# Second attention of a four-layer kernel: split of the maxima on GpSimd, projection and low half in the order of steps, first batch on VectorE

## The chip, the cores and the metric

One core of one Trainium2 chip runs the whole program in one launch. The metric is device time in microseconds (us), the median of several runs. The profile is one further execution of the same program, recorded instruction by instruction. Engines: PE is TensorE (PEld its weight loads), DVE is VectorE, ACT is ScalarE, POOL is GpSimd, SP is SyncE, which issues DMAs.

## What is computed

Four layers over x of 16 x 256 x 128 floats, each added to x after a layer norm: a masked attention, a mixture of 8 experts (each token takes 2 of them), a second attention with 16 heads of 8, and a feed-forward layer. The change is within the second attention:

```python
def _mha(x, Wq, bq, Wk, bk, Wv, bv, Wo, bo):
    q = jnp.einsum('bse,hde->bhsd', x, Wq) + bq[None, :, None, :]
    k = jnp.einsum('bse,hde->bhsd', x, Wk) + bk[None, :, None, :]
    v = jnp.einsum('bse,hde->bhsd', x, Wv) + bv[None, :, None, :]
    scores = jnp.einsum('bhsd,bhtd->bhst', q, k) / jnp.sqrt(jnp.asarray(D, x.dtype))
    w = jax.nn.softmax(scores, axis=-1)
    o = jnp.einsum('bhst,bhtd->bhsd', w, v)
    ...
    return o @ Wo.T + bo
x = x + _L0_ffn_ref(_layernorm(x, axis=-1), ...)
x = x + _L1_attn_ref(_layernorm(x, axis=-1), ...)
```

## The kernel before

The second attention (`attention1`) takes one batch of 256 positions at a time, as two tiles of 128 partitions. It is a software pipeline written out by hand: every engine runs a loop over b from -4 to 16 and, within it, over 16 steps s (one per head), and each piece of work sits at a fixed step. Engines run their instructions in order and meet only through semaphores, so the place of a piece in an engine's list decides what stands behind it when it waits.

What happens in an iteration b, by step:

- For batch b, `score` at every step: two matmuls of the head's keys against its queries into one of two PSUM banks; ScalarE's `exp` turns the bank into `prob`. The score of step n waits for the exp of step n - 2, whose bank it takes. `weigh` at steps 5, 9, 13 and, of the next iteration, 1: sixteen matmuls that weigh the values of four heads. ScalarE's `output` takes their result at steps 6, 10, 14 and 2.
- For batches b + 1 and b + 2, `maximum` at every step, nine heads ahead (`AHEAD`): the same product the other way round into one of three PSUM banks (`work`), of which VectorE takes the row maxima (`stat`). The head's scores later have the maximum subtracted within the matmul, so all 16 maxima of a batch are split into two halves of 16 bits (`split_maxima`, VectorE, after step 6), transposed on TensorE (`transpose_maxima`, step 9), copied by ScalarE and put into the operands by a DMA before score 0 of the next iteration.
- For batch b + 3: the layer norm's `moments` on VectorE (step 1), reciprocal root and `norm` on GpSimd, `transpose_x` on TensorE (step 8), its high half on ScalarE and its low half (`low_x`) on VectorE, `project_v` (step 11), `project_qk` (step 12), then `high_qk` on ScalarE, `low_qk` on VectorE and six DMAs on SP into the operands `qk`, the first of them (`fresh`) a reset of the rows that hold maxima.
- For batch b - 1: `turn_output` at steps 4 and 7 (four 128 x 128 transposes in float32 each), VectorE's `normalise` after each, `turn_back` (step 10), `turned_output` on ScalarE, `project_out` (step 13), `residual` on VectorE (step 14). They all use one PSUM bank, `tail`.
- For batch b + 4, GpSimd fetches the two experts' rows of each token with four indirect DMAs, weighs them and adds them to x (`add_experts`); it also adds the bias of the output (`add_bo`).

The three `work` banks are a ring over three kinds of work: transposed x, maxima, and the product of `project_qk`. A filling of the ring waits until the filling three before it is emptied by VectorE. VectorE's list in an iteration is: maxima of all steps, with the moments after maximum 1, the two normalisations after 4 and 7, the split after 6, `low_x` ahead of maximum 8, `low_qk` after maximum 12 and the residual after 14.

## Time and profile before

| | us |
|---|---|
| median of 3 runs | 1159.7 (1159.67 to 1160.62) |
| the profiled execution | 1165.17 |
| its span, first to last instruction | 1163.5 |
| second attention within the span | about 788 to 1087 |

In the profile a timeline row gives the start, the duration, the engine, the line of the kernel and what is written from what. An idle time in brackets names what ended it. A float32 matmul appears as more than one row instruction; the counts of the groups show how many. A duration of TensorE includes a tail that overlaps the next instruction, so its pace is read from start to start.

### The profile page before, as it was taken

What the parts mean: (1) busy time and instruction counts of PE and PEld (TensorE: products, weight loads), DVE (VectorE), ACT (ScalarE), POOL (GpSimd) and SP (SyncE); (2) the same over time, 40 slices, a digit from 0 to 9 for tenths busy, and PEclk for the clock granted to TensorE, in tenths of its full rate; (3) what the DMA queues carried; (4) which work ended last, traced back from release to release, by engine and by line L of the source; (5) the groups of instructions that cost most, each with busy time, mean ns of one, the idle gap of its engine ahead of it and who ended that gap; (6) DMA issues with size and microseconds to landing.
All of it is one profiled execution on the core that took longest, in us unless ns stands there. A gap on an engine that the chain in (4) does not pass through costs nothing. (4 is left out here: it accounts for less than half of the span.)

```text
span 1163.5 us, 26336 instructions
## 1 busy us (share of the span) xinstructions
PE 955.1 (82%) x9024; PEld 691.7 (59%) x9024; DVE 828.4 (71%) x1931; ACT 690.2 (59%) x1320; POOL 501.9 (43%) x608
## 2 busy tenths in 40 slices
PE   4889998999999898974169988881898888888487
PEld 3677887878878787864036655660344444443265
DVE  5676678788888788745157777751879999983495
ACT  3675666766766566630056676650357777777385
POOL 4353454747474646454510001117756666610132
PEclk9798999999999999986579999995569999999599
DMA  8332322221121221110223322111111111110012
GB/s 183 76 84 69 81 74 52 52 45 50 44 55 42 57 45 52 39 35 21 61 80 115 100 74 77 50 46 37 50 35 45 50 50 50 50 32 3 0 28 46
DMA packets 104561, 65.09 MB, mean 56 GB/s; under 512 B 17684, under 2 KB 100085, under 8 KB 104465
## 3 DMA queue, kind: packets, MB, share of 16 engines
q1 hardware_dynamic: 88384, 45.59, 15.9%
q0 software_dynamic: 5760, 13.02, 3.4%
q10 hardware_dynamic: 10320, 5.24, 1.6%
q8 instruction: 55, 0.90, 0.3%
q14 instruction: 42, 0.34, 0.1%
HBM read 29.43 MB, written 18.87 MB: 42 GB/s over the span
## 5 line engine op out<-in xcount | busy, mean ns | idle before, releaser
L438 POOL TENSOR_TENSOR prob_l<-prob,prob_h 128x512 f16<-128x512 f32 x128 | 148.7, 1162 | 195.3 <-ACT prob_h L530 144.0
L1620 ACT ACTIVATE prob<-bank 128x512 f32<-128x512 f32 x256 | 150.0, 604 | 50.8 <-PE bank L1794 45.9
L1687 DVE TENSOR_REDUCE stat<-bank 128x2 f32<-128x512 f32 x256 | 165.7, 684 | 19.0 <-PE bank L1804 17.9
L527 ACT ACTIVATE prob<-bank,mask 128x512 f32<-128x512 f32 x128 | 88.1, 688 | 90.0 <-PE bank L934 87.7
L979 PE MATMUL bank<-u_out,o 128*128 128x128 f32 x1024 | 140.4, 282 | 0.2 <-DVE o L695 0.2
L661 DVE TENSOR_TENSOR q<-bank,q 128x512 f16<-128x512 f32 x128 | 87.7, 687 | 61.8 <-ACT q L518 60.7
L979 PEld LDWEIGHTS bank<-u_out,o 128*128 128x128 f32 x1024 | 128.9, 198 | 1.8 <-DVE o L695 0.4
L1794 PE MATMUL bank<-qk 32*128 32x256 f16 x512 | 95.1, 284 | 23.1 <-ACT prob L1620 21.8
L934 PE MATMUL bank<-q,xk 128*128 128x256 f16 x768 | 106.0, 275 | 5.6 <-DMA q<-m_neg 5.3
L1804 PE MATMUL bank<-qk 32*128 32x256 f16 x512 | 90.1, 297 | 12.6 <-DMA qk<-low 6.0
L666 DVE TENSOR_REDUCE stat<-bank 128x4 f32<-128x512 f32 x128 | 86.0, 687 | 19.7 <-PE bank L913 18.4
L951 PE MATMUL bank<-prob_h,comb 128*128 128x256 f16 x512 | 91.5, 274 | 8.5 <-POOL prob_l L438 8.5
L695 DVE TENSOR_TENSOR o<-bank,num 128x512 f32<-128x512 f32 x128 | 87.3, 682 | 15.6 <-PE bank L964 14.9
L518 ACT ACTIVATE q<-bank 128x512 f16<-128x512 f32 x128 | 76.5, 598 | 33.6 <-PE bank L901 33.0
L1172 POOL DMA_DIRECT2D expert_out<-y x24 | 17.9, 747 | 181.2 <-ACT y L1236 181.2
L1302 DVE TENSOR_TENSOR hidden<-bank,gate 128x512 f32<-128x512 f32 (+1 forms) x96 | 56.1, 598 | 52.2 <-ACT gate L1219 52.0
L538 ACT ACTIVATE num<-bank 128x512 f32<-128x512 f32 x128 | 76.7, 599 | 20.3 <-PE bank L951 17.2
L530 ACT ACTIVATE prob_h<-bank,mask 128x512 f16<-128x512 f32 x128 | 87.5, 683 | 0.0
L934 PEld LDWEIGHTS bank<-q,xk 128*128 128x128 f16 x768 | 74.5, 99 | 16.0 <-DMA q<-m_neg 6.7
L1539 POOL DMA_INDIRECT rows<-expert_out,take x64 | 68.0, 1063 | 25.5 <-issue 12.4
L1794 PEld LDWEIGHTS bank<-qk 32*128 32x128 f16 x512 | 32.2, 94 | 76.3 <-ACT prob L1620 47.0
L460 POOL DMA_INDIRECT slots<-y,put x56 | 57.3, 1023 | 43.3 <-DVE put L793 28.4
(237 smaller groups left out, 2576.3 us busy)
## 6 DMA issues: line engine op xcount, KB each, us to landing
comb<-xs SPq DMA_DIRECT2D x128, 64.0 KB, 2.1
comb<-rows SPq DMA_DIRECT2D x128, 64.0 KB, 2.3
slots<-zeros ACTq DMA_DIRECT2D x5, 1024.0 KB, 5.9
x_raw<-slots SPq DMA_DIRECT2D x8, 640.0 KB, 5.0
w_raw<-in_w SPq DMA_DIRECT2D x8, 512.0 KB, 3.8
expert_out<-y POOLq DMA_DIRECT2D x16, 256.0 KB, 3.9
rows<-xs SPq DMA_DIRECT2D x64, 32.0 KB
w_raw<-in_w SPq DMA_DIRECT2D x32, 64.0 KB, 3.6
```

Of the source, the lines that this page charges most:

```text
L438: g.tensor_tensor(prob_l[:, u % 2, :], prob[:, u % 2, :], prob_h[:, u % 2, :], ALU.subtract).then_inc(low_ready, 1)
L527: s.activation(prob[:, u % 2, :], scores[u % 2][:, :], ACT.Exp, bias=mask[:, u:u + 1], scale=SM0)
L530: s.activation(prob_h[:, u % 2, :], scores[u % 2][:, :], ACT.Exp, bias=mask[:, u:u + 1], scale=SM0).then_inc(high_ready, 1)
L661: d.tensor_tensor(q_of(par, 1, t), by_head(work[t % 2]), q_of(par, 0, t), ALU.subtract).then_inc(work_done, 1)
L695: d.tensor_tensor(o[:, :, 64 * c:64 * c + 64].rearrange("p h (k s j) -> p k s h j", k=2, s=2)[:, :, k % 2, :, :], aux[:, :].rearrange("p ( ...
L934: last = t.matmul(bank[:, S * i:S * i + S], keys(par, kl, k), q[:, par, ql, k, :, :].rearrange("p h j -> p (h j)"), start=(i == 0 and n == ...
L951: last = t.matmul(wide[:, cols], comb[:, par, k, vl, :], parts[pl][:, cols], start=(i == 0 and n == 0), stop=(n == 2), skip_group_check=True)
L979: last = t.matmul(proj[:, P * tile:P * tile + P], o[:, h, P * tile:P * tile + P], u_out[:, h, :], start=(h == 0), stop=(h == H0 - 1))
L1620: s.activation(prob[:, h % (2 * PG1), :], scores[h % 2][:, :], ACT.Exp, scale=SM1).then_inc(prob_ready, 1)
L1687: d.tensor_reduce(stat[:, j % 2, h % PG1, h // PG1, :], bank_of("max", j, h)[:, :].rearrange("p (t k) -> p t k", t=2), AX.X, ALU.max).then ...
L1794: ins = t.matmul(scores[s % 2][:, S * c:S * c + S], pair[:, 1, P * c:P * c + P], pair[:, 0, :], start=True, stop=True)
L1804: ins = t.matmul(bank[:, S * i:S * i + S], pair[:, 0, P * i:P * i + P], pair[:, 1, :], start=True, stop=True)
```

## The change

- The split of the maxima moves from VectorE (two instructions) to GpSimd (three, chained), between `norm` and the third fetch.
- `project_qk` and `high_qk` move from step 12 to step 11, `project_v` from step 11 to step 13, ahead of `project_out`; `turned_output` moves from step 11 to step 10. VectorE takes `low_x` after maximum 8 instead of ahead of it; `low_qk` stays after maximum 12. The ring keeps two orders now, one of filling and one of emptying.
- The first batch's experts are added on VectorE with four fused instructions, and its normalisation is done on VectorE. GpSimd does only the reciprocal root for it, ahead of the fetches for batch 1.
- The reset of the operand rows (`fresh`) for the first four batches is issued once at the stage's start.
- ScalarE no longer waits for its own copy of the turned maxima before it signals.
- The four transposes in each `turn_output` become four matmuls against the same float32 identity.

```diff
@@ -1412,7 +1412,7 @@
 SETS1 = 4
 SPREADS = 6
 ONE_K = 32768.0
-STEP_X, STEP_QK = 8, 12
...
@@ -1431,9 +1431,33 @@
                 yield "qk", b + 3, 0
 
 
-RING1 = {task: n for n, task in enumerate(t for t in ring_order() if 0 <= t[1] < B)}
-SIDE1 = {task: n for n, task in enumerate((kind, j) for b in range(-4, B + 1) for kind, j in (("m", b + 1), ("v", b + 3))
-                                          if 0 <= j < B)}
+def emptied_order():
+
+    for b in range(-4, B + 1):
+        for s in range(H1):
+            yield "max", *max_at(b, s)
+            if s == STEP_X:
+                yield "x", b + 3, 0
+            if s == STEP_QK + 1:
+                yield "qk", b + 3, 0
+
+
+def numbered(order):
+
+    return {task: n for n, task in enumerate(task for task in order if 0 <= task[1] < B)}
+
+
+SIDE_STEPS = (("m", 1, 9), ("v", 3, 13))
+TAIL_STEPS = (("turn", -1, 4), ("turn again", -1, 7), ("back", -1, 10), ("out", -1, 13))
+FILLED1, EMPTIED1 = numbered(ring_order()), numbered(emptied_order())
+PLACES1 = list(FILLED1)
+SIDE1 = numbered((kind, b + later) for b in range(-4, B + 1) for kind, later, s in SIDE_STEPS)
+TAIL1 = numbered((kind, b + later) for b in range(-4, B + 1) for kind, later, s in TAIL_STEPS)
+
+
+def moved_by(j):
+
+    return 16 * (SETS1 + (SPREADS - 1) * (j + 1) + max(0, j + 1 - SETS1))
 
...
+    scaled = sb("scaled4", [P, PG1, NG1, 2], FP32)
...
@@ -1512,20 +1547,25 @@
             sp.wait_ge(qk_high, j + 1)
             if j >= SETS1:
                 sp.wait_ge(scores_full, H1 * (j - SETS1 + 1))
-            sp.dma_start(qk[3::16, n, :, :, :], fresh[:, :, :]).then_inc(qk_moved, 16)
+                make_fresh(n)
             sp.dma_start(qk[0::4, n, :, :, :], high[:, :, :]).then_inc(qk_moved, 16)
             sp.dma_start(qk[1::4, n, :, 1, :], high[:, 1, :]).then_inc(qk_moved, 16)
             sp.dma_start(qk[2::4, n, :, 0, :], high[:, 0, :]).then_inc(qk_moved, 16)
-            sp.wait_ge(work_done, ring("qk", j) + 1)
+            sp.wait_ge(work_done, emptied("qk", j))
             sp.dma_start(qk[1::4, n, :, 0, :], low[:, 0, :]).then_inc(qk_moved, 16)
             sp.dma_start(qk[2::4, n, :, 1, :], low[:, 1, :]).then_inc(qk_moved, 16)
 
+        def make_fresh(n):
+            sp.dma_start(qk[3::16, n, :, :, :], fresh[:, :, :]).then_inc(qk_moved, 16)
+
+        for n in range(SETS1):
+            make_fresh(n)
         for b in range(-4, B + 1):
             if exists(b + 1):
                 move_maxima(b + 1)
             if exists(b + 3):
                 move_qk(b + 3)
-        sp.wait_ge(qk_moved, 16 * SPREADS * B)
+        sp.wait_ge(qk_moved, moved_by(B - 1))
...
@@ -1555,12 +1595,22 @@
         def norm(j):
             pool.wait_ge(var_ready, j + 1)
             g.tensor_tensor(rstd[:, :], var_eps[:, :], minus_half[:, :], ALU.pow).then_inc(rstd_ready, 1)
+            if j == 0:
+                return
             pool.wait_ge(rstd_ready, j + 1)
-            if j > 0:
-                pool.wait_ge(work_full, ring("x", j - 1) + 1)
+            pool.wait_ge(work_full, filled("x", j - 1))
             for t in range(2):
                 g.tensor_scalar(xn[:, t, 0:D - 1], tile(j, t)[:, 0:D - 1], meanvar[:, t, 0:1], rstd[:, t:t + 1],
                                 ALU.subtract, ALU.mult).then_inc(xn_ready, 1)
+
+        def split_maxima(j):
+            pool.wait_ge(work_done, emptied("max", j, H1 - 1))
+            if j > 0:
+                pool.wait_ge(side_full, beside("m", j - 1))
+            chain.link(g.tensor_scalar(scaled[:, :, :, :], stat[:, j % 2, :, :, :], -1.0 / ONE_K, None, ALU.mult))
+            chain.link(g.tensor_copy(m_split[:, :, 0, :, :], scaled[:, :, :, :]))
+            g.tensor_tensor(m_split[:, :, 1, :, :], scaled[:, :, :, :], m_split[:, :, 0, :, :],
+                            ALU.subtract).then_inc(m_ready, 1)
 
         def add_bo(j):
             x = X[:, 2 * j:2 * j + 2, :]
@@ -1569,17 +1619,21 @@
 
         chain.link(g.memset(xn[:, :, D - 1:D], 1.0))
         for b in range(-4, B + 1):
+            if b == -3:
+                norm(0)
             if exists(b + 4):
                 fetch(b + 4, 0, 0)
                 fetch(b + 4, 0, 1)
-            if exists(b + 3):
+            if 0 < b + 3 < B:
                 norm(b + 3)
+            if exists(b + 1):
+                split_maxima(b + 1)
             if exists(b + 4):
                 fetch(b + 4, 1, 0)
                 fetch(b + 4, 1, 1)
             if exists(b + 3):
                 add_bo(b + 3)
-            if exists(b + 4):
+            if 0 < b + 4 < B:
                 add_experts(b + 4)
...
         def turned_maxima(j):
-            act.wait_ge(side_full, SIDE1["m", j] + 1)
+            act.wait_ge(side_full, beside("m", j))
             if j > 0:
                 act.wait_ge(m_moved, 16 * j)
-            s.activation(m_rows[:, :], side[0:2 * H1, 0:S], ACT.Copy).then_inc(m_turned, 1)
-            act.wait_ge(m_turned, j + 1)
-            act.sem_inc(side_done, 1)
+            s.activation(m_rows[:, :], side[0:2 * H1, 0:S], ACT.Copy).then_inc(side_done, 1)
 
         def exp(b, h):
             n = H1 * b + h
...
                     exp(b, h)
                 if h == 2 and exists(b - 1):
                     output(b - 1, NG1 - 1)
+                if h == 13 and exists(b + 3):
+                    values(b + 3)
                 if h in (6, 10, 14) and exists(b):
                     output(b, (h - 6) // 4)
                 if h == STEP_X and exists(b + 3):
                     high_x(b + 3)
                 if h == 9 and exists(b + 1):
                     turned_maxima(b + 1)
-                if h == 11 and exists(b - 1):
+                if h == 10 and exists(b - 1):
                     turned_output(b - 1)
                 if h == STEP_QK and exists(b + 3):
                     high_qk(b + 3)
-                if h == 13 and exists(b + 3):
-                    values(b + 3)
 
     @block.vector
...
+
+        def add_experts(j):
+            for k in range(TOP):
+                for i in range(2):
+                    x, to = tile(j, i), 2 * j + i
+                    dve.wait_ge(fetched[2 * k + i], 16 * (j + 1))
+                    if k:
+                        dve.wait_ge(added_first, i + 1)
+                    ins = d.scalar_tensor_tensor(x, rows[:, k, i, :], weight[:, k, to:to + 1], x, ALU.mult, ALU.add)
+                    ins.then_inc(added if k else added_first, 1)
+
+        def norm(j):
+            dve.wait_ge(rstd_ready, j + 1)
+            for t in range(2):
+                d.tensor_scalar(xn[:, t, 0:D - 1], tile(j, t)[:, 0:D - 1], meanvar[:, t, 0:1], rstd[:, t:t + 1],
+                                ALU.subtract, ALU.mult).then_inc(xn_ready, 1)
 
...
         def maximum(j, h):
-            dve.wait_ge(work_full, ring("max", j, h) + 1)
+            dve.wait_ge(work_full, filled("max", j, h))
             if h == 0 and j >= 2:
                 dve.wait_ge(m_ready, j - 1)
             d.tensor_reduce(stat[:, j % 2, h % PG1, h // PG1, :], bank_of("max", j, h)[:, :].rearrange("p (t k) -> p t k", t=2), AX.X,
                             ALU.max).then_inc(work_done, 1)
 
-        def split_maxima(j):
-            dve.wait_ge(work_done, ring("max", j, H1 - 1) + 1)
-            if j > 0:
-                dve.wait_ge(side_full, SIDE1["m", j - 1] + 1)
-            chain.link(d.tensor_scalar(m_split[:, :, 0, :, :], stat[:, j % 2, :, :, :], -1.0 / ONE_K, None, ALU.mult))
-            d.scalar_tensor_tensor(m_split[:, :, 1, :, :], stat[:, j % 2, :, :, :], -1.0 / ONE_K, m_split[:, :, 0, :, :],
-                                   ALU.mult, ALU.subtract).then_inc(m_ready, 1)
-
...
@@ -1716,36 +1776,41 @@
                                ALU.mult, ALU.subtract).then_inc(w_ready, 1)
         for b in range(-4, B + 1):
             for s in range(H1):
-                if s == STEP_X and exists(b + 3):
-                    low_x(b + 3)
                 j, h = max_at(b, s)
                 if exists(j):
                     maximum(j, h)
+                if s == 0 and b == -4:
+                    add_experts(0)
                 if s == 1 and exists(b + 3):
                     moments(b + 3)
-                if s == 4 and exists(b - 1):
-                    normalise(b - 1, 0)
-                if s == H1 - 1 - AHEAD and exists(b + 1):
-                    split_maxima(b + 1)
-                if s == 7 and exists(b - 1):
-                    normalise(b - 1, 1)
-                if s == STEP_QK and exists(b + 3):
-                    low_qk(b + 3)
+                    if b + 3 == 0:
+                        norm(0)
+                if s in (4, 7) and exists(b - 1):
+                    normalise(b - 1, (s - 4) // 3)
+                if s == STEP_X and exists(b + 3):
+                    low_x(b + 3)
                 if s == 14 and exists(b - 1):
                     residual(b - 1)
+                if s == STEP_QK + 1 and exists(b + 3):
+                    low_qk(b + 3)
...
         def free(kind, j, i=0):
-            if ring(kind, j, i) >= 3:
-                pe.wait_ge(work_done, ring(kind, j, i) - 2)
+            n = FILLED1[kind, j, i]
+            if n >= 3:
+                pe.wait_ge(work_done, emptied(*PLACES1[n - 3]))
             return bank_of(kind, j, i)
 
         def free_side(kind, j):
             if SIDE1[kind, j]:
                 pe.wait_ge(side_done, SIDE1[kind, j])
+
+        def free_tail(kind, j):
+            if TAIL1[kind, j]:
+                pe.wait_ge(tail_done, TAIL1[kind, j])
...
@@ -1766,6 +1831,7 @@
             ins.then_inc(side_full, 1)
 
         def project_qk(j):
+            pe.wait_ge(work_done, emptied("x", j))
             bank = free("qk", j)
             for i in range(2):
                 out = bank[:, S * i:S * i + S]
...
@@ -1820,24 +1886,28 @@
         def turn_output(b, i):
             if i == 0:
                 pe.wait_ge(oT_ready, NG1 * b + NG1)
-            if b or i:
-                pe.wait_ge(tail_done, 3 * b + i)
+            free_tail(("turn", "turn again")[i], b)
             for g in range(NG1):
-                ins = t.transpose(tail[:, P * g:P * g + P], oT[:, b % 2, g, P * i:P * i + P], ident[:, :])
+                ins = t.matmul(tail[:, P * g:P * g + P], oT[:, b % 2, g, P * i:P * i + P], ident[:, :],
+                               start=True, stop=True)
             ins.then_inc(tail_full, 1)
 
...
         def turn_back(b):
-            pe.wait_ge(tail_done, 3 * b + 2)
+            pe.wait_ge(tail_done, after("turn again", b))
+            free_tail("back", b)
             for i in range(2):
...
         def project_out(b):
-            pe.wait_ge(oT2_ready, b + 1)
+            pe.wait_ge(tail_done, after("back", b))
+            free_tail("out", b)
             for i in range(2):
                 ins = t.matmul(tail[:, P * i:P * i + P], oT2[:, P * i:P * i + P], wo[:, :], start=True, stop=True)
             ins.then_inc(tail_full, 1)
...
 
+        side_work = {"turn": lambda b: turn_output(b, 0), "turn again": lambda b: turn_output(b, 1), "back": turn_back, "m": transpose_maxima, "out": project_out,
+                     "v": project_v}
...
@@ -1850,22 +1920,13 @@
                     maximum(j, h)
                 if s == 1 and exists(b - 1):
                     weigh(b - 1, NG1 - 1)
-                if s == 4 and exists(b - 1):
-                    turn_output(b - 1, 0)
                 if s in (5, 9, 13) and exists(b):
                     weigh(b, (s - 5) // 4)
-                if s == 7 and exists(b - 1):
-                    turn_output(b - 1, 1)
-                if s == 9 and exists(b + 1):
-                    transpose_maxima(b + 1)
-                if s == 10 and exists(b - 1):
-                    turn_back(b - 1)
-                if s == 11 and exists(b + 3):
-                    project_v(b + 3)
+                for kind, later, place in SIDE_STEPS + TAIL_STEPS:
+                    if s == place and exists(b + later):
+                        side_work[kind](b + later)
                 if s == STEP_QK and exists(b + 3):
                     project_qk(b + 3)
-                if s == 13 and exists(b - 1):
-                    project_out(b - 1)
```

## Rows read from the trace of the kernel before

**Rows 1.** The profile's page: its first line
```profile
span 1163.5 us, 26336 instructions
```

**Rows 2.** Busy time in stretches (count, share): PE, PEld, DVE, ACT, POOL; clock; DMA
```profile
950.00:1000.00 50.00, 44.53 (x530) 22.55 (x524) 45.61 (x105) 38.21 (x84) 33.69 (x41) 1.00 0.16 45
862.00:866.00 4.00, 4.00 (x32) 2.03 (x24) 2.22 (x5) 1.54 (x5) 3.82 (x6) 0.61 0.12 33
```

**Rows 3.** Timeline, VectorE: start, duration, engine, line, operation, names, shapes, count [idle <-releaser]
```profile
820.66 0.69 DVE L1680 TENSOR_TENSOR low<-bank,high 128x512 f16<-128x512 f32 x1 [1.33 <-ACT high L1597]
...
851.77 0.69 DVE L1680 TENSOR_TENSOR low<-bank,high 128x512 f16<-128x512 f32 x1 [1.29 <-ACT high L1597]
...
871.12 0.69 DVE L1680 TENSOR_TENSOR low<-bank,high 128x512 f16<-128x512 f32 x1 [0.68 <-ACT high L1597]
...
930.59 0.69 DVE L1680 TENSOR_TENSOR low<-bank,high 128x512 f16<-128x512 f32 x1 [0.68 <-ACT high L1597]
...
945.46 0.69 DVE L1680 TENSOR_TENSOR low<-bank,high 128x512 f16<-128x512 f32 x1 [0.68 <-ACT high L1597]
```

**Rows 4.** Timeline, TensorE matmuls, steps 4 to 9 of one batch, full clock
```profile
936.37 0.66 PE L1826 MATMUL bank<-ident,oT 128*128 128x128 f32 x4
...
937.28 1.07 PE L1815 MATMUL bank<-prob,va 128*32 128x256 f32 x16
...
939.64 0.28 PE L1794 MATMUL bank<-qk 32*128 32x256 f16 x1
...
940.13 0.39 PE L1794 MATMUL bank<-qk 32*128 32x256 f16 x2
940.75 0.39 PE L1804 MATMUL bank<-qk 32*128 32x256 f16 x2 [0.23 <-DVE stat L1687]
941.06 1.07 PE L1815 MATMUL bank<-prob,va 128*32 128x256 f32 x16
941.95 0.28 PE L1781 MATMUL bank<-ident,m_split 128*32 128x128 f16 x2
```

**Rows 5.** Timeline, ScalarE, steps 7 and 8 of that batch
```profile
939.47 1.19 ACT L1620 ACTIVATE prob<-bank 128x512 f32<-128x512 f32 x2
940.56 0.38 ACT L1591 ACTIVATE xT<-bank 128x256 f16<-128x256 f32 x1
```

**Rows 6.** Timeline, VectorE, steps 6 and 7 of that batch
```profile
939.89 0.19 DVE L1695 SCALAR_TENSOR_TENSOR m_split<-stat,m_split 128x32 f16<-128x32 f32 x1
940.00 0.68 DVE L1687 TENSOR_REDUCE stat<-bank 128x2 f32<-128x512 f32 x1
```

**Rows 7.** Groups of instructions, 785 to 1085 us: busy us, mean ns, idle before
```profile
L1826 PE MATMUL bank<-ident,oT 128*128 128x128 f32 x128 | 22.8, 305 | 1.2 <-DVE o L1702 0.7 <-ACT oT L1626 0.5
...
L1838 PE MATMUL bank<-wo,oT 128*128 128x128 f32 x61 | 11.3, 305 | 0.5 <-ACT oT L1630 0.5
```

**Rows 8.** Timeline, TensorE, eight such instructions in a row, first attention
```profile
301.03 1.06 PE L979 MATMUL bank<-u_out,o 128*128 128x128 f32 x8
```

**Rows 9.** Timeline, TensorE, first turn of the output after the last batch
```profile
1080.19 1.11 PE L1826 MATMUL bank<-ident,oT 128*128 128x128 f32 x4 [0.51 <-ACT oT L1626]
```

**Rows 10.** Timeline, all engines, the first two batches
```profile
795.45 0.61 POOL L1550 TENSOR_TENSOR rows<-rows,weight 128x256 f32<-128x256 f32 x1 [0.21 <-DMA rows<-expert_out,take]
...
796.90 0.49 DVE L1664 BATCH_NORM_STATS2 stats<-X 128x6 f32<-128x128 f32 x2 [7.49 <-POOL X L1553]
...
797.66 1.05 POOL L1539 DMA_INDIRECT rows<-expert_out,take  x1 [0.79 <-POOL X L1553]
...
800.06 0.74 POOL L1557 TENSOR_TENSOR rstd<-var_eps,minus_half 128x2 f32<-128x2 f32 x1
...
814.49 0.69 PE L1754 MATMUL bank<-ident,xn 128*128 128x128 f32 x2 [1.45 <-POOL xn L1562]
```

**Rows 11.** Groups of instructions of GpSimd, whole run, by form
```profile
L1562 POOL TENSOR_SCALAR xn<-X,meanvar,rstd 128x127 f32<-128x127 f32 x32 | 26.4, 826 | 1.8
...
L448 POOL TENSOR_SCALAR var_b<-var_b 128x4 f32<-128x4 f32 x8 | 1.9, 234 | 1.6 <-POOL var_b L447 1.6
```

## What the change will do to the time

> **What bounds the kernel now.** I read the page first, then busy time in stretches, then the timeline of one batch, engine by engine, and last the waits behind each gap. The span is 1163.5 us [rows 1] and the execution took 1165.17, so 1.7 us lie around the span; the median of the runs is 1159.7. My sum is of differences within the profiled execution, and I add it to the median, which assumes that a difference carries over unchanged.
>
> At the full clock the stage is regular: one batch lasts from 930.59 to 945.46, 14.87 us [rows 3]. In 50 us of it TensorE is busy 44.5, VectorE 45.6, ScalarE 38.2 and GpSimd 33.7 [rows 2]. Two engines are near full, so shares decide nothing; what does is who waits last at each step. On TensorE I can account for the whole batch. From `weigh` at step 9 to step 14 it doesn't wait. From step 14 to step 4 it waits for exps, since a score takes its bank from the exp two before. From `weigh` at step 5 (937.28) to `weigh` at step 9 (941.06) it loses time twice [rows 4]. Score 8 starts at 939.64 and score 9 at 940.13, 0.49 later, where two matmuls of 0.12 (the pair's 0.39 less one matmul's 0.27) would take 0.24: 0.25 of waiting for exp 7, the first of the pair that starts at 939.47 and whose two take 1.19 [rows 5]. Then maximum 9 comes at 940.75, and `weigh` 0.31 after it. An ordinary maximum goes out with its score, so `weigh` could have started at 940.44: 0.62 us lost. It waits for a ring bank that maximum 7 leaves, and VectorE takes maximum 7 at 940.00, right behind the split, whose second instruction is the one at 939.89 [rows 6]. That is the only place in a batch where VectorE holds TensorE.
>
> **The split on GpSimd.** It takes about 0.6 us out of VectorE's list just ahead of maximum 7 (two instructions, from the end of maximum 6 to 940.00), so the 0.62 go. On GpSimd three instructions of 128 x 32 take their place. The trace shows none of that size: the small one is 234 ns, the larger one 826 ns for 127 elements [rows 11]. I take 0.28 each, near the small row, with gaps 1.0 in all; the ends are 0.7 and 2.7. What has to wait for them is `transpose_maxima` behind `weigh` at step 9, on TensorE at 941.95, or 4.2 us after `weigh` 5 in the new order; the last maximum is ready some 2.1 after `weigh` 5. So there are 2.1 us for it, and 1.0 is hidden. Queued behind it on GpSimd are two fetches, the bias and the additions for the next batches. GpSimd idles a third of the batch [rows 2], so 1.0 more doesn't bind. Cost nothing, at the far end 0.6 a batch.
>
> **The turns of the output.** The largest term is one that the change is not named after: eight transposes a batch become float32 matmuls. `project_out` has two such matmuls a batch, 32 in all, and its group counts 61 instructions, that is 64 with three records missing: two each. `turn_output` has 128 transposes and counts 128: one each [rows 7]. Eight instructions of that shape in a row take 1.06 us, so (1.06 - 0.28) / 7 = 0.11 apiece [rows 8], and the four transposes at 936.37 pace alike, (0.66 - 0.305) / 3 = 0.12 [rows 4, 7]. A turn therefore grows by four instructions, 0.44 us. Bounds: nothing, if the compiled form is one pass, and 0.48 by the other row. At the half clock the last turn takes 1.11 for four, so (1.11 - 0.48) / 3 = 0.21 apiece and 0.85 more for a turn, 0.9 with its transition; 0.48 is my estimate of one instruction there from 0.28 at the full clock [rows 8, 9]. Between these rows a float32 matmul costs twice a transpose. The Trainium skill, "TensorE: Matmul & The Clock Gate", section "Terms", has transpose mode "4× faster for FP32"; by it each turn would grow by 1.3 us, and the result would lie above 1180, which the rows exclude, since both forms are in them.
>
> The turn at step 4 lies on the path: score 5 follows it directly. +0.44. The turn at step 7 pushes transpose_x and steps 8 and 9: +0.44, of which 0.25 only fills the wait for exp 7.
>
> **`low_x` behind maximum 8.** TensorE's maximum 10 needs the bank of x. ScalarE makes the high half 0.49 after exp 8 and takes 0.38 [rows 5]; exp 8 now follows a later score 8, and VectorE's 0.42 come after. I get the bank free 0.14 after TensorE would want it. Bounds 0 and one maximum, 0.68 [rows 6].
>
> **Projections.** `project_v` moves behind `weigh` 13 on TensorE and `project_qk` ahead of maximum 12. The sum of TensorE's work from step 9 to step 14 is the same, and TensorE is what limits there: -0.05 for one transition less, bounds 0 and -0.1. VectorE's wait for the high half, 0.68 [rows 3], goes, but VectorE then waits for TensorE's maximum 14 instead, as it does now. `turned_output` one step earlier delays exp 11 by its 0.3 us, which lies ahead of score 13's need. ScalarE's dropped self-wait is in its idle time.
>
> **One batch at the full clock:** -0.62 - 0.25 + 0.88 + 0.14 - 0.05 = +0.10. For b = 2 to 12, eleven batches: **+1.1**. In 13, 14 and 15 nothing is normalised or projected any more and the wait for VectorE isn't there, so the turn at step 4 costs 0.44 and the other hides behind exp 7: **+1.3**. After the last batch the two turns stand in one serial chain with the normalisations at the half clock: **+1.8** [rows 9].
>
> **The start.** Batch 0 now is added on VectorE as its rows land, the last at 795.4 [rows 10]: some 0.3, then the moments as before (0.98), the root (0.74). GpSimd is free for batch 1 at about 797.5, and with the gap of up to 0.79 before its fetch it starts 0.2 to 0.6 later than at 797.66. It saves in return the rest of norm(0), root and two normalisations at 826 ns with gaps, 2.7 us [rows 10, 11]. Since TensorE's transposition of batch 1 at 814.49 waits for GpSimd, **-2.2** (bounds -2.7 and -1.5). What hid there is late next: from batch 1 on the maxima pace, with VectorE idle 1.33 for the high half [rows 3]. The projection one step ahead overlaps with a maximum; `low_x` later gives some back. -0.45 for each of two batches, **-0.9** (bounds 0 and -2). Dropping the reset from SP's list (0.65 us) helps batch 0 only, which then waits for batch 1's x: nothing. Batch 1's scores run at the half clock: the turn at step 4 costs 0.9, and of the one at step 7 all but 0.1 vanishes in the wait that the split leaves: **+1.0**.
>
> **Sum:** 1.1 + 1.3 + 1.8 - 2.2 - 0.9 + 1.0 = +2.1, so 1159.7 + 2.1 = **1161.8 us**, 0.18% up.
>
> **Rivals.**
> - The matmuls cost no more than the transposes (one pass, or the second hidden). Then a batch is 0.62 shorter less 0.14, about -0.55 with the projection, eleven times -6.0, the start -3.1, the rest nothing: 1150.6. For it: TensorE has waits left for exps. Against it: the counts in [rows 7], and that score 5 follows the turn at once.
> - Slower by the clock. The full clock begins within 862 to 866, where the mean is 0.61 [rows 2]; TensorE had then been busy nearly without a gap since batch 0's scores. A batch around it takes 19.35 us (851.77 to 871.12) against 14.87 [rows 3]. If the new gaps near the start (waits for x emptied, earlier scores) postpone the rise by one batch, 4.5 us are added: 1166. It decides once the rise moves by more than 1 us relative to the work. For it: the start's rhythm changes. Against it: TensorE's work at that point only becomes denser.
> - The split comes too late: at 2.7 us and more (826 ns each and gaps), 0.6 a batch for twelve batches, 1169. It decides from 2.1 us. Against it: the small row.
> - Clock earlier. Before the rise TensorE's work was partly transposes, and in the last turns the clock is at half [rows 2, 9]. If matmuls in their place bring the full clock one turn sooner and keep it through the last turns, some 1 us is saved at the start and 2.5 at the end: 1158.3. The Trainium skill, same page, section "Part 4: PE-mode transpose", says that a transpose "doesn't count as PE-busy the same way", which is the rule by which this would happen; nothing in this trace tests it.
> - The new turns hide in part behind the waits for exps, which I saw as fixed: 1156.
>
> **Chances.** My forecast, with its own range 1158.5 to 1165: 0.52 (of it 0.28 within 0.2% of before, 0.24 above). Turns free 0.13; clock late 0.12; split late 0.05; clock early 0.08 (0.05 same, 0.03 faster); turns half hidden 0.10 (0.06 faster, 0.04 same). About 0.2%, 2.3 us, is what a measurement of this kernel can tell from no change. Faster 0.13 + 0.03 + 0.06 = 0.22; same 0.28 + 0.05 + 0.04 = 0.37; slower 0.24 + 0.12 + 0.05 = 0.41. The range goes from 1152, inside the first rival's reach, to 1167, past the late clock; beyond it I leave about 0.2.
>
> **What would show it.** In the changed kernel's profile: L-groups of the turn with 256 instructions instead of 128, and 0.44 more from its start to score 5; the batch at the full clock within 14.8 and 15.1 us from one `low` to the next; no wait of TensorE for VectorE's maxima at step 9; the split on GpSimd within 1.2 us and `transpose_maxima` not waiting for it; the transposition of batch 1 at about 812.3 and the first exp some 3 us earlier; the turns after the last batch about 2.0 instead of 1.1 us each. A batch under 14.5 would prove the turns' price wrong; one over 15.3 a wait that I haven't seen; a clock that rises elsewhere would move the total without touching the batch.

## The result, and the profile after

The changed kernel takes 1152.9 us against 1162.0 before (medians of 20 runs each). The ratio is 0.9934, with an interval of 0.9911 to 0.9956. Medians are of all runs; ratios, means and the fit below leave out every run more than 1.5% above the fastest of its kernel. I had forecast 1161.8 against 1159.7, slightly slower. The profiled execution took 1152.91 (before: 1165.17), so the two profiles differ by 12.3 us, and the medians by 9.1.

Page of the changed kernel, its first line, which answers to [rows 1]:

```profile
span 1151.2 us, 26638 instructions
```

Busy time in stretches, changed kernel (us, then PE, PEld, DVE, ACT and POOL with counts, granted clock, DMA share, GB/s), which answers to [rows 2]:

```profile
950.00:1000.00 50.00, 44.82 (x547) 25.70 (x543) 44.56 (x97) 38.71 (x84) 35.79 (x50) 1.00 0.19 54
838.00:842.00 4.00, 4.00 (x35) 1.60 (x34) 2.42 (x5) 2.47 (x6) 2.87 (x5) 0.50 0.06 16
842.00:846.00 4.00, 3.92 (x47) 1.99 (x44) 3.40 (x6) 3.53 (x8) 3.40 (x6) 0.90 0.19 56
```

At the full clock little has changed: VectorE 44.6 instead of 45.6, GpSimd 35.8 instead of 33.7. The large difference is where the full clock begins. I count from the stage's start, its first VectorE operation on `w_raw`. Timelines, VectorE, before and then changed:

```profile
787.70 0.56 DVE L1712 TENSOR_TENSOR w_raw<-w_raw,w_last 127x384 f32<-127x384 f32 x1 [6.98 <-PEq L2178]
```

```profile
785.89 0.56 DVE L1772 TENSOR_TENSOR w_raw<-w_raw,w_last 127x384 f32<-127x384 f32 x1 [6.98 <-PEq L2239]
```

The clock was at half until 842 and 0.90 in the next four, so it rose at 842.8, 56.9 us after the stage's start. Before, it rose between 862 and 866 [rows 2], by the same working 77.4 us after the start. That is 20.5 us sooner, a little more than one iteration of the stage at half clock (17.6 to 19.4 us from one `low` to the next).

Timeline of the changed kernel, VectorE: each `low` of the queries and keys, batches 2 to 5 and three in the middle, which answers to [rows 3]:

```profile
828.94 0.68 DVE L1748 TENSOR_TENSOR low<-bank,high 128x512 f16<-128x512 f32 x1
844.39 0.68 DVE L1748 TENSOR_TENSOR low<-bank,high 128x512 f16<-128x512 f32 x1
858.80 0.68 DVE L1748 TENSOR_TENSOR low<-bank,high 128x512 f16<-128x512 f32 x1
873.72 0.68 DVE L1748 TENSOR_TENSOR low<-bank,high 128x512 f16<-128x512 f32 x1
...
918.45 0.68 DVE L1748 TENSOR_TENSOR low<-bank,high 128x512 f16<-128x512 f32 x1
933.37 0.68 DVE L1748 TENSOR_TENSOR low<-bank,high 128x512 f16<-128x512 f32 x1
948.28 0.68 DVE L1748 TENSOR_TENSOR low<-bank,high 128x512 f16<-128x512 f32 x1
```

The wait for the high half is gone from every row. A batch at full clock takes 14.91 us instead of 14.87. Within the stage the gain lies at its start: counted from there, the `low` of batch 2 comes 3.4 us earlier than before, batch 3's 5.6, batch 4's 10.5, and it stays at 10.5 for batch 5. The step from 5.6 to 10.5 is the batch that before still ran mostly at half clock. By batch 15's `low` 10.0 are left, and the stage ends 7.9 us earlier after its start than before. The rest of the 12.3 us lies outside it: 1.8 ahead of the stage and 2.6 behind it, where the kernel is unchanged.

Timeline of the changed kernel, TensorE matmuls of one batch, from one `weigh` (L1881) to the next at steps 1, 5 and 9, which answers to [rows 4]:

```profile
936.94 1.07 PE L1881 MATMUL bank<-prob,va 128*32 128x256 f32 x16
...
939.02 0.28 PE L1860 MATMUL bank<-qk 32*128 32x256 f16 x1 [0.46 <-ACT prob L1672]
...
939.35 1.16 PE L1891 MATMUL bank<-ident,oT 128*128 128x128 f32 x8
...
940.76 1.07 PE L1881 MATMUL bank<-prob,va 128*32 128x256 f32 x16
...
942.31 1.16 PE L1891 MATMUL bank<-ident,oT 128*128 128x128 f32 x8
...
944.16 1.07 PE L1881 MATMUL bank<-prob,va 128*32 128x256 f32 x16
...
945.04 0.28 PE L1847 MATMUL bank<-ident,m_split 128*32 128x128 f16 x2
```

A turn is now eight instructions and takes 1.16 instead of 0.66, and nowhere from `weigh` 5 (940.76) to `weigh` 9 (944.16) does TensorE wait for a maximum, as it did in [rows 4].

Groups of instructions of the changed kernel, 785 to 1080 us (busy us, mean ns, idle before), which answer to [rows 7], and the new operations of the split and of the first batch:

```profile
L1891 PE MATMUL bank<-ident,oT 128*128 128x128 f32 x256 | 37.1, 288 | 1.2 <-DVE o L1762 0.7 <-ACT oT L1678 0.5
L1906 PE MATMUL bank<-wo,oT 128*128 128x128 f32 x64 | 11.3, 301 | 0.6 <-ACT oT L1682 0.6
L1610 POOL TENSOR_SCALAR scaled<-stat 128x32 f32<-128x32 f32 x16 | 4.9, 304 | 46.6 <-DVE stat L1755 46.6
L1612 POOL TENSOR_TENSOR m_split<-scaled,m_split 128x32 f16<-128x32 f32 x16 | 3.9, 245 | 1.4
L1611 POOL CAST m_split<-scaled 128x32 f16<-128x32 f32 x16 | 3.4, 210 | 1.1
L1718 DVE SCALAR_TENSOR_TENSOR X<-rows,weight,X 128x128 f32<-128x128 f32 x4 | 1.4, 362 | 4.8 <-DMA rows<-expert_out,take 4.8
L1724 DVE TENSOR_SCALAR xn<-X,meanvar,rstd 128x127 f32<-128x127 f32 x2 | 0.6, 342 | 0.8 <-POOL rstd L1597 0.8
```

Timeline of the changed kernel, GpSimd's split in that batch:

```profile
943.01 0.31 POOL L1610 TENSOR_SCALAR scaled<-stat 128x32 f32<-128x32 f32 x1 [1.36 <-DVE stat L1755]
943.38 0.21 POOL L1611 CAST m_split<-scaled 128x32 f16<-128x32 f32 x1
943.68 0.24 POOL L1612 TENSOR_TENSOR m_split<-scaled,m_split 128x32 f16<-128x32 f32 x1
```

It begins 2.25 us after `weigh` 5 and is done at 943.92, 1.1 us before `transpose_maxima` at 945.04, which doesn't wait.

Timeline of the changed kernel, TensorE, the two turns after the last batch, which answer to [rows 9]:

```profile
1070.53 1.16 PE L1891 MATMUL bank<-ident,oT 128*128 128x128 f32 x8 [0.50 <-ACT oT L1678]
1072.36 1.16 PE L1891 MATMUL bank<-ident,oT 128*128 128x128 f32 x8 [0.68 <-DVE o L1762]
```

Both run at the full clock, where before four transposes took 1.11 at half.

### The profile page after: what moved, and what is told of

It is laid out like the page before. It is cut to its first block and busy times, and to the rows that moved or that the text cites. A ratio compares the mean times of both kernels' runs of the same rounds, so it can differ in the third digit from the quotient of the medians.

```text
span 1151.2 us, 26638 instructions
## 1 busy us (share of the span) xinstructions
PE 948.2 (82%) x9152; PEld 703.1 (61%) x9152; DVE 823.8 (72%) x1905; ACT 691.1 (60%) x1320; POOL 509.1 (44%) x650
## 5 line engine op out<-in xcount | busy, mean ns | idle before, releaser
L1860 PE MATMUL bank<-qk 32*128 32x256 f16 x512 | 88.4, 277 | 21.9 <-ACT prob L1672 21.6
L1302 DVE TENSOR_TENSOR hidden<-bank,gate 128x512 f32<-128x512 f32 (+1 forms) x96 | 56.2, 599 | 51.8 <-ACT gate L1219 51.7
L1870 PE MATMUL bank<-qk 32*128 32x256 f16 x512 | 78.5, 292 | 8.8 <-DMA qk<-low 4.6
L899 PE MATMUL bank<-xk,g_split 128*128 128x256 f16 x256 | 70.8, 277 | 5.3 <-DVE q L661 3.1
L460 POOL DMA_INDIRECT slots<-y,put x56 | 57.1, 1020 | 40.3 <-DVE put L793 25.4
```

The source lines that it names most:

```text
L1860: ins = t.matmul(scores[n % 2][:, S * c:S * c + S], pair[:, 1, P * c:P * c + P], pair[:, 0, :], start=True, stop=True)
```

## The experiments

**How they are read.** The times of one kernel spread over 10 us and more, along with the mean granted clock of each run (before: from 1154.1 us at 0.922 to 1179.9 at 0.898). So I took, for each run, the time that TensorE spent at the half clock, (1 - mean clock) x 2 x span, and fitted time against it within each kernel, over 282 runs of 18 kernels. One microsecond more at half clock costs 0.334 us (standard error 0.009). A kernel's difference from before, in the mean, then splits in two: **clock**, 0.334 times the difference in half-clock time, and **work**, the rest (with its 95% interval). The changed kernel: -8.5 us, of which clock -9.2 (1.5 either way) and work +0.6 (0.8 either way). The clock shares of the other kernels are uncertain by 1.2 to 3.7 us. "Before" is here the mean of 104 runs made next to the experiments, in four groups (e1 to e4, e5 to e8, e9 to e12, e13 to e16), each on a chip of its own. The clock share is that of the whole run, not of the stage's rise alone, and where an edit shortens a stretch at half clock the fit books a third of that under clock too. The batch is the mean from one `low` to the next at the full clock; the rise is counted from the stage's start, in the profiled execution.

| kernel | ratio | batch | rise | clock | work |
|---|---|---|---|---|---|
| before | 1 | 14.87 | 77.4 | 0 | 0 |
| changed | 0.9934 | 14.91 | 56.9 | -9.2 | +0.6 |
| e1 changed, turns as transposes | 0.9810 | 14.13 | 60.0 | -9.0 | -11.1 |
| e2 before, turns as matmuls | 1.0072 | 15.2 | 81.0 | -0.3 | +8.7 |
| e3 before, first batch on VectorE | 0.9980 | 14.87 | 75.0 | -1.5 | -0.4 |
| e4 before, split on GpSimd | 0.9886 | 14.27 | 60.5 | -3.9 | -8.6 |
| e5 before, that for one batch | 0.9963 | 14.88 | 60.2 | -3.2 | -0.3 |
| e6 changed, one split back | 0.9917 | 14.91 | 52.4 | -11.1 | +1.2 |
| e7 before, order of projections | 0.9887 | 14.73 | 60.2 | -10.1 | -2.0 |
| e8 changed, matmuls from batch 12 on | 0.9835 | 14.13 | 56.8 | -7.9 | -10.0 |
| e9 e7, values at step 11 | 0.9982 | 14.65 | 77.4 | +1.4 | -2.9 |
| e10 e7, queries at step 12 | 0.9975 | 14.77 | 76.8 | -0.2 | -1.6 |
| e11 e7, `low_x` ahead of maximum 8 | 0.9911 | 14.73 | 60.4 | -6.4 | -2.8 |
| e12 e1, `low_x` ahead of maximum 8 | 0.9810 | 14.3 | 56.2 | -7.9 | -10.6 |
| e13 e1 with filler matmuls | 0.9930 | 14.13 | 67.2 | -3.5 | -6.9 |
| e14 before, resets ahead | 0.9970 | 14.88 | 77.2 | -3.6 | -0.9 |
| e15 order in iteration 0 only | 0.9984 | 14.86 | 77.5 | -3.2 | 0.0 |
| e16 changed, first batch back | 0.9962 | 14.91 | 60.3 | -6.9 | +1.1 |

**The turns: e1 and e2.** Theory A: the matmuls only cost time, and the clock came sooner for another reason. Rival B: the matmuls bring the clock. e1 is the changed kernel with

```diff
-                ins = t.matmul(tail[:, P * g:P * g + P], oT[:, b % 2, g, P * i:P * i + P], ident[:, :],
-                               start=True, stop=True)
+                ins = t.transpose(tail[:, P * g:P * g + P], oT[:, b % 2, g, P * i:P * i + P], ident[:, :])
```

> The changed kernel with the eight turns of the output as transposes again, all else kept. Theory A (what the prediction's sum says): a batch at the full clock is some 0.5 us shorter than the changed kernel's 14.91, about 14.35, the group of turns counts 128 instructions, the end of the stage gets some 1.5 us shorter, and the whole lies about 7 us under the changed kernel, near 1146. Theory B (the matmuls are what brought the full clock earlier and kept it through the last turns): the clock rises about 20 us later in the stage than in the changed kernel (some 77 instead of 57 us after the stage's start) and is at half in the last turns; that gives back 7 to 9 us, and the whole lies at the changed kernel's time or above it, 1152 to 1155.

and e2 is the kernel before with that edit the other way round.

> The kernel before with nothing changed but the turns, which become matmuls. Theory A: TensorE's list grows by 0.88 us a batch, of which about half falls into the wait for VectorE, so a batch takes about 15.3 instead of 14.87; with the end of the stage some 8 us slower than before in all, if the clock rises where it did. Theory B: the clock rises a batch or more earlier and stays full in the last turns, so that the whole is no more than 1 to 2 us slower than before, or faster.

e1 takes 1140.8 us, 0.9810 [0.9760, 0.9861], and is the fastest of all; its clock rises at 60.0. e2 takes 1171.1, 1.0072 [1.0036, 1.0109], with the rise at 81.0. B falls: the matmuls alone bring no earlier clock, and without them it stays. The order of events excludes it as well. Timeline of the changed kernel, TensorE, the first turn of the stage:

```profile
849.87 1.16 PE L1891 MATMUL bank<-ident,oT 128*128 128x128 f32 x8
```

It starts 7 us after the clock rose (842.8), and in e1 the first turn (851.37) comes 5 us after the rise too: turns of either form come too late to bring the early clock. Up to there the changed kernel and e1 run the same list on every engine, and so do e8 and, up to its rise, e6; up to 52 us after the stage's start their matmuls start within 0.03 us of one another. Their rises lie at 56.9, 60.0, 56.8 and 52.4, so differences of this size between profiles say nothing about an edit. Timeline of e1, TensorE, one batch:

```profile
936.13 0.66 PE L1891 MATMUL bank<-ident,oT 128*128 128x128 f32 x4
...
937.04 1.07 PE L1881 MATMUL bank<-prob,va 128*32 128x256 f32 x16
...
938.58 0.66 PE L1891 MATMUL bank<-ident,oT 128*128 128x128 f32 x4
...
940.20 1.07 PE L1881 MATMUL bank<-prob,va 128*32 128x256 f32 x16
```

A turn takes 0.66 instead of 1.16. From `weigh` 5 to `weigh` 9 it is 3.16 us here and 3.40 in the changed kernel, over the rest of the batch 10.97 and 11.51: the turn at step 7 costs 0.24, since half of it hides, and the one at step 4 0.54. Together 0.78 a batch, 11.7 us of work in all (+0.6 less -11.1).

**The first batch: e3.** The kernel before with `add_experts(0)` and `norm(0)` on VectorE, the rest of GpSimd's list as it was:

```diff
         for b in range(-4, B + 1):
+            if b == -3:
+                norm(0)
...
-            if exists(b + 4):
+            if 0 < b + 4 < B:
                 add_experts(b + 4)
```

> The kernel before with only the first batch's additions and normalisation on VectorE. Theory A: the transposition of batch 1 comes 2.2 to 2.4 us earlier after the stage's start, the batch stays at 14.87, the whole is 2.2 us faster. Theory C (the earlier start is what lets the clock rise a batch earlier): 7 us more, so 9 us faster, with the rise near 57 us after the stage's start instead of 77.

The transposition of batch 1 starts 24.4 us after the stage's start instead of 26.8, as in the changed kernel, and in the profile every later `low` keeps that lead (batch 4's at 81.0 instead of 83.4). The whole is 0.9980 [0.9943, 1.0017], which fits a gain of 2.4 us and none at all. The fit has -1.5 for the clock (2.8 either way) and -0.4 for the work (1.0 either way), but part of a stretch saved at half clock stands under clock. The rise is late, at 75.0. So an earlier batch 1 alone doesn't bring the early clock, and its own 2.4 us are seen in the profile and not told from nothing in the times.

**The split: e4.** The kernel before with `split_maxima` in GpSimd's list, behind `norm`, as in the changed kernel:

```diff
                 norm(b + 3)
+            if exists(b + 1):
+                split_maxima(b + 1)
...
-                if s == H1 - 1 - AHEAD and exists(b + 1):
-                    split_maxima(b + 1)
```

> The kernel before with only the split of the maxima on GpSimd (three instructions). Theory A: the wait of maximum 9 for VectorE goes, a batch takes 14.3 us instead of 14.87, twelve batches give 7 us. Theory D (VectorE's list is not what holds TensorE, or the split on GpSimd is late): a batch stays at 14.8 to 14.9 and nothing is gained. In both the clock rises where it does before, 77 us after the stage's start, unless the rise moves from run to run by itself: then it differs here too, although nothing ahead of it has changed but the split.

Timeline of e4, TensorE and then VectorE:

```profile
936.38 1.07 PE L1817 MATMUL bank<-prob,va 128*32 128x256 f32 x16
...
939.55 1.07 PE L1817 MATMUL bank<-prob,va 128*32 128x256 f32 x16
```

```profile
915.42 0.69 DVE L1692 TENSOR_TENSOR low<-bank,high 128x512 f16<-128x512 f32 x1 [0.47 <-ACT high L1609]
929.68 0.69 DVE L1692 TENSOR_TENSOR low<-bank,high 128x512 f16<-128x512 f32 x1 [0.47 <-ACT high L1609]
```

The stretch is 3.17 us instead of 3.78, the batch 14.26: the split's 0.6 us a batch are real. In this profile the clock rises at 60.5, so this part seems to bring it too. The clock share is -3.9 (1.9 either way), since the profile has 41 us at half clock near the stage's end where before has 24.

**Which wait: e5 and e6.** In the kernel before, TensorE waits three times in the iteration before the early rise: for a `low` at 47.3 us after the stage's start, for a maximum at 51.7, and at 57.1 for a maximum behind the split. Timeline of the kernel before, TensorE:

```profile
834.97 0.60 PE L1804 MATMUL bank<-qk 32*128 32x256 f16 x2 [0.88 <-DVE low L1680]
...
839.43 0.60 PE L1804 MATMUL bank<-qk 32*128 32x256 f16 x2 [0.25 <-DVE stat L1687]
...
844.79 0.60 PE L1804 MATMUL bank<-qk 32*128 32x256 f16 x2 [0.30 <-DVE stat L1687]
```

Theory F: the last of these keeps the clock down. e5 puts only the split of batch 1 on GpSimd, in the kernel before:

```diff
+            if b == 0:
+                split_maxima(b + 1)
...
-                if s == H1 - 1 - AHEAD and exists(b + 1):
+                if s == H1 - 1 - AHEAD and exists(b + 1) and b != 0:
```

> The kernel before, in which one split of the sixteen, that of batch 1 within iteration 0, is done on GpSimd. Every other instruction is where it was, so a batch at the full clock takes 14.87 us as before. Theory F (the wait of maximum 9 for VectorE in iteration 0, 0.3 us at 57 us after the stage's start, is what holds back the clock): the wait is gone, the clock rises near 57 to 61 us after the stage's start instead of 75 to 81, and the whole is 4 to 5 us faster than before (some 18 us of work at the full clock instead of half, at 19.4 against 14.87 us a batch). Rival G (the rise is chance, or comes from the shorter later batches): rise at 75 to 81 and no gain beyond 0.6 us.

e6 does the reverse: in the changed kernel that one split goes back to VectorE.

> The changed kernel, in which the split of batch 1 alone is back on VectorE. The mirror of the run above. Theory F: the wait at step 9 of iteration 0 is back (0.2 to 0.4 us, at half clock), the clock rises 17 to 20 us later, at 74 to 81 us after the stage's start, a batch stays at 14.91, the whole is 4 to 5 us slower than the changed kernel, near 1157. Rival G: the rise stays at 57 to 61, and the whole stays at 1153.

The profile of e5 fits F: the batch is as before, the wait at 57.1 is gone and the rise is at 60.2. It also shows what such a rise is worth. Timeline of e5, VectorE, the `low` of batch 4:

```profile
868.05 0.69 DVE L1692 TENSOR_TENSOR low<-bank,high 128x512 f16<-128x512 f32 x1 [0.68 <-ACT high L1609]
```

That is 76.26 us after the stage's start (791.79) instead of 83.42 (871.12 in [rows 3]), 7.2 us sooner for a rise 17.2 us sooner. The times say less: 0.9963 [0.9934, 0.9992], a clock share of -3.2 (2.6 either way). e14 below has just such times (0.9970, clock -3.6) and a late rise in its profile. So that one split of sixteen is enough stands on one profile.

The mirror was meant to bring the wait back and didn't. e6 takes 1152.7 us. Timeline of e6, VectorE, the split of batch 1:

```profile
837.32 0.18 DVE L1762 TENSOR_SCALAR m_split<-stat 128x32 f16<-128x32 f32 x1
```

The clock rises 0.2 us after it starts, at 52.4, ahead of the matmul that would wait for it, and TensorE's next matmuls show no such wait. So e6 neither bears F out nor refutes it.

**The order of the projections: e7, e9, e10, e11, e15, e14.** e7 is the kernel before with the change's order and all that goes with it (`low_x` behind maximum 8, resets ahead, no self-wait), and with transposes, the split on VectorE and the first batch on GpSimd:

```diff
-STEP_X, STEP_QK = 8, 12
+STEP_X, STEP_QK = 8, 11
...
+SIDE_STEPS = (("m", 1, 9), ("v", 3, 13))
+TAIL_STEPS = (("turn", -1, 4), ("turn again", -1, 7), ("back", -1, 10), ("out", -1, 13))
```

> The changed kernel with the split on VectorE, the first batch on GpSimd and the turns as transposes, so that against the kernel before only the projections' order (with low_x behind maximum 8, the early reset and the dropped self-wait of ScalarE) is left. The sum says: the wait of maximum 9 stays, low_x later costs up to 0.14 where TensorE has no slack, so a batch takes 14.8 to 14.95; the first exp comes about 0.9 us earlier after the stage's start; with the clock as before the whole is 0 to 2 us faster than before. Rival H (the projections' order pays in every batch, since VectorE no longer waits 0.68 us for the high half): a batch under 14.5 and 5 us or more of gain.

1150.0 us, 0.9887 [0.9846, 0.9927]: the batch is only 0.14 shorter, and most of the gain is the clock (-10.1, 1.7 either way). Timeline of e7, TensorE, and then its busy time in stretches:

```profile
844.43 0.60 PE L1871 MATMUL bank<-qk 32*128 32x256 f16 x2 [0.30 <-DVE stat L1750]
```

```profile
844.00:848.00 4.00, 3.70 (x30) 1.47 (x29) 2.19 (x5) 1.77 (x5) 3.04 (x6) 0.50 0.07 18
848.00:852.00 4.00, 3.53 (x45) 1.94 (x44) 3.50 (x7) 3.58 (x9) 2.04 (x2) 0.95 0.27 77
```

The wait that F blamed is still there, and 4 us later the clock rises all the same. So F is at most one way, not the cause. I then took the order apart. e9 is e7 with the values' projection back at step 11, e10 is e7 with the queries' back at step 12, e11 is e7 with `low_x` ahead of maximum 8:

```diff
 e9
-SIDE_STEPS = (("m", 1, 9), ("v", 3, 13))
+SIDE_STEPS = (("m", 1, 9), ("v", 3, 11))
 e10
-STEP_X, STEP_QK = 8, 11
+STEP_X, STEP_QK = 8, 12
 e11
             for s in range(H1):
+                if s == STEP_X and exists(b + 3):
+                    low_x(b + 3)
...
-                if s == STEP_X and exists(b + 3):
-                    low_x(b + 3)
```

> The kernel with only the projections' order changed (12 us faster than before, mean clock of its runs 0.928 against 0.915, rise of the clock 60 us after the stage's start), with project_v back at step 11, ahead of project_qk. Theory J (the queries' projection one step earlier is what moves the clock and gives the time): mean clock stays near 0.928, rise near 60, a batch 14.7 to 14.8, the whole within 2 us of 1150. Rival K (project_v's later place is what counts): mean clock 0.915 to 0.918, rise at 75 to 81, whole near 1161.

> The same kernel with project_qk back at step 12 and project_v kept at step 13. Theory J: the gain goes, mean clock 0.915 to 0.918, VectorE waits about 0.7 us for the high half again, a batch 14.8 to 14.9, whole 1160 to 1163. Rival K: mean clock 0.928 and the whole near 1150.

> The same kernel with low_x back ahead of maximum 8. My sum: low_x behind maximum 8 costs up to 0.14 us a batch only where TensorE has no other wait; here TensorE waits for maximum 7 anyway, so a batch stays within 0.1 of 14.73. Rival L (low_x behind the maximum is where the batch got 0.14 shorter than before, since VectorE frees maximum 8's bank earlier): a batch returns to 14.87. Mean clock 0.928 if low_x has no part in it.

e9 and e10 both fall back to the late clock (1161.0 and 1163.5 us), e11 keeps the early one (1151.9). `low_x` has no part in it, and each half of the order is needed: the clock shares are +1.4 and -0.2 (1.5 and 3.7 either way) against -6.4 in e11 and -10.1 in e7. All of them keep the resets ahead, `turned_output` at step 10 and ScalarE's dropped self-wait, so these alone don't bring the early clock. In e9 TensorE is busier from 844 to 848 than in e7 (4.00 of 4.00 us against 3.70), and the clock rises 13 us later:

```profile
844.00:848.00 4.00, 4.00 (x33) 2.21 (x32) 2.20 (x4) 2.85 (x6) 2.06 (x2) 0.50 0.14 40
860.00:864.00 4.00, 3.69 (x38) 2.30 (x38) 3.90 (x9) 2.64 (x7) 3.05 (x5) 0.87 0.02 4
```

e9 starts its stage 4.6 us earlier than e7 (783.6 and 788.2), so from there the distance is 17.2 us. The wait for `low` some 46 to 47 us after the start is 1.38 in e9, 0.62 in e7, 0.88 before. Theory P then was that the order acts within iteration 0 alone, as one split did in e5. e15 has `step_qk(b)` return 11 and `step_v(b)` 13 only for b = 0. e14 has only the resets ahead, from the same bundle:

```diff
+        for n in range(SETS1):
+            make_fresh(n)
         for b in range(-4, B + 1):
```

> The kernel with only the projections' order changed (1150.0, clock 0.928), in which project_qk at step 11 and project_v at step 13 hold for iteration 0 alone and steps 12 and 11 for all others. Theory P (the order of iteration 0 lets the clock rise one iteration earlier, and that is what the order is worth): rise near 60 us after the stage's start, mean clock 0.920 or more, whole 4 to 8 us faster than before, near 1156. Rival Q (the order pays through all iterations): rise at 75 to 81 and the whole near 1161, as with either half of the order alone.

> The kernel before with only the resets of the operand rows for the first four batches issued at the stage's start. Nothing on TensorE's, VectorE's or ScalarE's list moves, and only batch 0, which then waits for batch 1's x, gets its operands earlier: the whole within 1 us of before. If the place of the clock's rise belongs to the order of work, it rises at 75 to 81 us after the stage's start as in the kernel before, with the mean clock at 0.915; if it is chance from run to run, it may be at 52 to 61 here.

e15 is 0.9984 [0.9949, 1.0019] with the rise at 77.5: P isn't borne out, and the order seems to have to hold in earlier iterations too. e14 is 0.9970 [0.9944, 0.9997] with the rise at 77.2 and the batch unchanged: the resets don't bring it. Its clock share of -3.6 (1.2 either way) with the late rise shows that this share also holds what other stretches of the run do. The profiles of e10 and e15 are of executions well above their medians (1168.9 and 1169.1 us against 1163.5 and 1159.7), so for these two the times carry the verdict; for e15, with a clock share of -3.2 (3.4 either way), they carry it weakly.

**The first batch within the change: e16.** The changed kernel with the first batch's additions and normalisation back on GpSimd:

```diff
-            if b == -3:
-                norm(0)
...
-            if 0 < b + 4 < B:
+            if exists(b + 4):
                 add_experts(b + 4)
```

> The changed kernel with the first batch's additions and normalisation back on GpSimd. The sum: the transposition of batch 1 comes 2.2 to 2.4 us later after the stage's start, a batch stays at 14.91, the rise of the clock comes at 57 to 63 us after the start, the whole 2 us slower than the changed kernel, near 1155. Rival R (the first batch's part moves the rise by an iteration): rise at 75 or later and 6 us slower.

1156.6 us, 0.9962 [0.9933, 0.9992], with the rise at 60.3. It is 2.7 us slower in the mean than the changed kernel, as I had expected, by the fit 0.5 of it work and 2.3 clock. The two intervals overlap (0.9911 to 0.9956 and 0.9933 to 0.9992), and the two weren't timed side by side. So a gain of some 2 us from the first batch on VectorE is likely and not shown, and the 3 us between the two rises are within what one list alone varies by.

**The end: e8.** Matmuls might still pay after the last batch, where the changed kernel kept the full clock up to 1074.9. e8 is e1 with

```diff
+                if b >= 12:
+                    ins = t.matmul(tail[:, P * g:P * g + P], oT[:, b % 2, g, P * i:P * i + P], ident[:, :],
+                                   start=True, stop=True)
+                else:
```

> The changed kernel with transposes in the turns of batches 0 to 11 and matmuls in those of the last four. Against the kernel with transposes everywhere (1140.8 median, profiled with the half clock from 13 us before the last maxima's end of the stage on, 44 us in all at the end) theory B for the end of the stage alone (matmuls keep the full clock where little else runs): the half clock at the end shrinks from some 40 us to about 20, the last batches take 13.5 to 14 us each, and the whole is 2 to 4 us faster than with transposes everywhere, near 1138. Theory A without it: two to three turns at 0.44 us on the path and the last at more, 2 us slower, near 1143.

1145.6 us, against 1140.8 for e1 (6 runs each, work -10.0 and -11.1, within their intervals of 1.8). Its profile has 27 us at half clock around the stage's end and that of e1 44, yet e8's median is no better. No gain from matmuls at the end is shown. Nor are they needed for the full clock there: e7 has transposes only, and its last turns both take 0.66. Timeline of e7, TensorE:

```profile
1072.07 0.66 PE L1892 MATMUL bank<-ident,oT 128*128 128x128 f32 x4 [0.50 <-ACT oT L1673]
1073.41 0.66 PE L1892 MATMUL bank<-ident,oT 128*128 128x128 f32 x4 [0.68 <-DVE o L1765]
```

**A faster version still: e12 and e13.** e12 is e1 with `low_x` ahead of maximum 8, as before the change; e13 is e1 with two filler matmuls a step in iterations -2 and -1, into `tail`, which holds nothing then:

```diff
+                if b in (-2, -1):
+                    t.matmul(tail[:, 0:P], ident16[:, :], ident16[:, :], start=True, stop=True)
+                    t.matmul(tail[:, 0:P], ident16[:, :], ident16[:, :], start=True, stop=True)
```

> The best kernel so far (the changed one with transposes in the turns, 1140.8) with low_x back ahead of maximum 8. My sum: TensorE's maximum 10 no longer waits for the bank of x, so a batch is 14.13 or up to 0.1 shorter, and the whole 0 to 1.5 us faster. Rival L: a batch 14.2 to 14.3 and 1 to 2 us slower.

> The changed kernel with transposes in the turns (1140.8), and two more matmuls of 128 x 128 on the identity at every step of iterations -2 and -1, into the bank that the turns use later; their result is never read. Theory M (TensorE's full clock comes once its list has few gaps, whatever fills them): the clock rises within iteration -1 or early in iteration 0, at 30 to 50 us after the stage's start instead of 57 to 60, iteration 0 takes 14 to 15 us instead of 17, and the whole is 2 to 5 us faster, near 1137. Rival N: only real work counts, or the fillers delay the maxima by 0.2 us a step at the half clock: the rise stays at 57 to 60 and the whole is 0 to 4 us slower.

e12 takes 1143.3 us with a batch of 14.3 instead of 14.13: the later `low_x` is worth 0.17 a batch, though the whole can't be told from e1. e13 is 10.8 us slower than e1, 1151.6. Busy time in stretches of e13:

```profile
802.00:806.00 4.00, 0.69 (x4) 0.22 (x4) 1.49 (x6) 0.00 (x0) 3.05 (x5) 0.86 0.23 65
850.00:854.00 4.00, 3.44 (x34) 1.47 (x26) 2.40 (x5) 1.98 (x6) 2.72 (x3) 0.66 0.40 117
852.00:856.00 4.00, 3.16 (x44) 1.55 (x43) 2.96 (x7) 2.82 (x6) 1.51 (x2) 0.91 0.34 88
```

Behind the first fillers, which ended at 801.5, the clock was up for a short while, in a stretch where TensorE had little to do (0.69 of 4 us busy). It fell again and came back at 67.2 only, 7 us later than in e1. The fillers also stood in the way: the transposition of batch 2 came at 40.7 instead of 37.4 us.

## Why the prediction was wrong

**The bound and the split.** The 0.62 us a batch that TensorE lost to VectorE's split was right: 3.78 to 3.17 in e4. The split on GpSimd takes 0.76 us of work in three instructions, 0.91 with gaps (predicted 0.28 each and 1.0 in all; measured 0.30, 0.21 and 0.25 in the mean), and is hidden. The slack was 2.1 us by my working. What is left of it behind the split is 1.1, as it should be.

**The turns.** Eight instructions a turn, 256 in all, was right; each was to cost 0.44 more and costs 0.50, just outside my 0.48. Where they meet exps, half of the second one hides (0.24 left, predicted 0.19). A batch was to cost +0.63 for both; it costs +0.78. The order, with `low_x` behind maximum 8, was to cost +0.09 (0.14 - 0.05) and brings 0.14 (e7). The two misses cancel: -0.60 + 0.78 - 0.14 = +0.04 was measured, +0.10 forecast.

**`low_x` later.** I had the bank free 0.14 late. e7 and e11 have the same batch, 14.73, while with the split gone from VectorE it gains 0.17 (e1 and e12). The bound of zero was too high: there is a gain that I had left out.

**The start.** The transposition of batch 1 was to come 2.2 us sooner and came 2.4 sooner. The `low` of batch 2 was to come 3.1 sooner and came 3.4. What this is worth in the total isn't settled: e3 has the first, keeps its 2.4 us in the profile, and its times can't be told from before.

**The end.** From the last `low` to the end of the stage the turns were to cost +3.1, of it 1.3 in batches 13 to 15 and 1.8 in the two serial turns. They cost +2.1 (52.1 to 54.2), and all of it ahead of the two serial turns. From the first of these to the residual both kernels take 6.5 us, since eight instructions at the full clock (1.16) last about as long as four at half (1.11). So batches 13 to 15 cost 2.1 instead of 1.3, and the 1.8 didn't come, because the full clock lasted longer.

**The failed step: the clock.** My sum left the rise where it was and gave "the clock earlier" a chance of 0.08 and 3.5 us, "the clock late" 0.12. It came 20.5 us sooner. A rise 17.2 us sooner is worth 7.2 us in the profile of e5, and 20.5 us are worth 6.9 at 0.334 each, twice the 3.5 of that rival; the clock share of the whole run is -9.2, so some 2 us of it lie in other stretches. The term of +1.0 for batch 1's turns at half clock fell with it, since they ran at the full clock. The mechanism that I gave the early clock was also wrong: the rise comes 7 us ahead of the first turn. I had cited the Trainium skill, "TensorE: Matmul & The Clock Gate", section "Part 4: PE-mode transpose", by which transposes count less as activity. Turns run ahead of the rise only where it is late, and there the clock comes at 77.4 with transposes (before) and at 81.0 with matmuls (e2), so these traces give the rule no support at the rise. What brings it forward is the order of both projections, shown by profile and times (e7 and e11, not e9 or e10), and, by one profile each, the split on GpSimd, even of one batch (e4, e5). I had argued that TensorE's work at this point "only becomes denser", and weighed this against a late clock without asking what it does for an early one.

**Work alone.** With the clock's share taken out, the change costs +0.6 (0.8 either way); I had summed +2.1. The working of a batch came out within 0.06 us, though by two misses that cancel, and the stage's start within 0.3. The forecast was lost on a quantity that I took to be fixed. The range, 1152 to 1167, still holds 1152.9, but by its width and not by the mechanism.

**What stays open.** What decides on the early or the late rise isn't settled. No run takes the order, or the split of all batches, back out of the changed kernel, so which of the two brings the rise there isn't shown either. The profiles fall into two groups, 52 to 61 us (changed, e1, e4 to e8, e11, e12, e16) and 75 to 81 (before, e2, e3, e9, e10, e14, e15), with e13 between. All of the early ones either lack the 0.30 us wait at 57.1, or have both projections in the new order. That sentence describes the profiles and explains nothing: one wait of TensorE (0.62 in e7, 1.38 in e9) differs where the order does, but e15 has the order in iteration 0 and not the clock. One profile stands for each kernel. The times follow it in most, but the clock shares of e4 and e5 (-3.9 and -3.2), with the early rise, are no larger than those of e14 and e15 (-3.6 and -3.2), with the late one.

## What to carry to other kernels

Where a stage runs at half clock for its first 60 to 80 us, the moment of the rise is part of the critical path: find it before summing, and give an iteration's worth either way (7 us here) its own chance. Then look at what runs ahead of the rise: only that can have moved it. Compare kernels by work and clock apart, by fitting each kernel's times against its half-clock time, or a small change in work is read from a difference that the clock made. The split is of the whole run, and an edit that shortens work at half clock stands in both parts. And take a bundle apart before keeping it: here one of its parts, matmuls for transposes, cost 11.7 us, and the bundle without it, e1 at 0.9810, is the version to keep (e12 can't be told from it).

## What the runs showed of the hardware

- The time at half clock costs 0.334 us a microsecond (282 runs), and it varies between runs of the same kernel (171 to 220 us before) by enough to move the whole by 10 us and more.
- The rise in the stage falls into two groups, 52 to 61 and 75 to 81 us after the start. It lies 17.2 us apart for a wait of 0.3 us (e5 against before, one profile each) and for the place of one projection (e9 against e7). Within the early group it varies by 8 us for the same list.
- Extra small matmuls ahead of the work brought a short rise and a later lasting one (e13: 67.2 against 60.0).
- A transpose isn't held at the half clock's pace: four take 0.66 at the full clock (e7, last turns) and 1.11 at half (before, last turns).
- On TensorE a float32 matmul with the identity costs twice a transpose of the same shape: eight instructions and 1.16 us against four and 0.66. The Trainium skill, same page, section "Terms", has transpose mode "4× faster for FP32"; the measured factor decides.
- GpSimd does 128 x 32 in 0.21 (cast), 0.25 (difference) and 0.30 us (scaling); VectorE normalises 128 x 127 in 0.34 us where GpSimd takes 0.82.
